# One spreading matmul per pair of heads instead of two, and the layer norms' subtract-and-scale on GpSimd instead of VectorE

## The edit

Part one: the tile `rden_parts` holds, in float32r, the high part of the reciprocals on partitions 0 to 15 of each block of 32 and the low part on partitions 16 to 31 (one VectorE instruction: high part times `lo_rows`, plus the reciprocal, where `lo_rows` is 0 or -1 by partition). The selecting matrix has ones at both places, so that one matmul per pair adds high and low part. GpSimd builds `lo_rows` with 8 more selections in the setup, and the matrix with 8 in place of 4. Part two: the subtract-and-scale of all layer norms (8 instructions for the input norm of a group, 4 for each of the three others) moves from VectorE to GpSimd, just behind GpSimd's inverse standard deviation. VectorE also waits for the setup's constants ahead of its first reciprocal.

```diff
...
         probs_all = sb("probs", [P, 4, 4, N])
         probs = probs_all[0:S]
         rden = a_f32[:, 0, :]
-        rden_hi, rden_lo = sb("rden_hi", [P, TOK], F32R), sb("rden_lo", [P, TOK], F32R)
+        rden_hi, rden_parts = sb("rden_hi", [P, TOK], F32R), sb("rden_parts", [P, TOK], F32R)
+        lo_rows = sb("lo_rows", [P, 1])
 
         xs = sb("xs", [P, 4, GB, D])
         x1, x2, x3, x_out = (xs[:, i] for i in range(4))
...
                 select(den_sel[:].rearrange("p r (a k) -> p r a k", k=4), [[-1, 4], [0, 8], [1, 4]], 0, 0, ALU.not_equal, 1.0)
                 pool.sem_inc(s_den_sel, 1)
                 pool.memset(pair_sel32[:], 0.0)
+                pool.memset(lo_rows[:], 0.0)
                 pool.memset(b2col[:], 0.0)
                 pool.memset(gate_s[:], 0.0)
                 pool.memset(vd[:], 0.0)
...
                 pool.memset(part_scale[:], 1.0)
                 step(pool.memset(disp[:], 0.0))
                 pool.sem_inc(s_zero, 1)
+
+                for k in range(4):
+
+                    select(lo_rows[:], [[0, 1]], 32 * k - 1, -1, ALU.is_ge, 0.0)
+                    select(lo_rows[:], [[0, 1]], 32 * k + 15, -1, ALU.is_ge, -1.0)
                 for q in range(4):
-
-                    select(pair_sel32[:, 2 * q:2 * q + 2, :].rearrange("p a (s n) -> p a s n", s=2),
-                           [[-64, 2], [-32, 2], [0, 64]], -q, 1, ALU.not_equal, 1.0)
+                    for part_at in (0, 16):
+                        select(pair_sel32[:, 2 * q:2 * q + 2, :].rearrange("p a (s n) -> p a s n", s=2),
+                               [[-64, 2], [-32, 2], [0, 64]], -q - part_at, 1, ALU.not_equal, 1.0)
                 step(pool.tensor_tensor(same_unit[:], ident[:, 0:M], ident[:, M:], ALU.add))
                 select(head_mask[:], [[-64, 2], [-DH1, HALF]], 0, 1, ALU.is_ge, 0.0)
                 select(head_mask[:], [[64, 2], [DH1, HALF]], DH1 - 1, -1, ALU.is_ge, 0.0)
...
                 pool.tensor_tensor(a_rs[:], a_rs[:], neg_half[:, 0:1].broadcast_to([P, 2 * GB]), ALU.pow)\
                     .then_inc(sems["a_rstd"], 1)
 
+            def n_norm(t):
+                wait(pool, "a_rstd", t, 1)
+                for b in range(GB):
+                    last = pool.tensor_scalar(x_nrm[:, b, :], x_in[:, b, :], a_mv[:, b, 0:1], a_rs[:, b:b + 1], ALU.subtract, ALU.mult)
+                last.then_inc(sems["x_normed"], 1)
+                for b in range(GB):
+                    last = pool.tensor_scalar(c_nrm[:, b, :], c_in[:, b, :], a_mv[0:S, GB + b, 0:1], a_rs[0:S, GB + b:GB + b + 1],
+                                              ALU.subtract, ALU.mult)
+                last.then_inc(sems["c_normed"], 1)
+
             def a_xb(t):
                 if not (isinstance(t, int) and t == 0):
                     wait_moved(pool, "wo", t - 1)
                 pool.tensor_tensor(xb[:], x_in[:], group(bo0_b), ALU.add).then_inc(sems["xb_ready"], 1)
 
-            def norm(t, w):
+            def norm(t, w, src):
                 wait(pool, "b_stats", t, w + 1)
                 pool.tensor_tensor(b_rs[:], b_mv[:, :, 1], eps[:, 0:1].broadcast_to([P, GB]), ALU.add).then_inc(sems["b_var"], 1)
                 wait(pool, "b_var", t, w + 1)
                 pool.tensor_tensor(b_rs[:], b_rs[:], neg_half[:, 0:1].broadcast_to([P, GB]), ALU.pow).then_inc(sems["b_rstd"], 1)
+                wait(pool, "b_rstd", t, w + 1)
+                for b in range(GB):
+                    last = pool.tensor_scalar(b_nrm[:, b, :], src[:, b, :], b_mv[:, b, 0:1], b_rs[:, b:b + 1], ALU.subtract, ALU.mult)
+                last.then_inc(sems["b_normed"], 1)
 
             def a_x1(t):
-                norm(t, 0)
+                norm(t, 0, x1)
                 wait_moved(pool, "wo", t)
                 pool.tensor_tensor(xbias[:], x1[:], group(bout_b), ALU.add).then_inc(sems["xbias_ready"], 1)
 
             def b_ln3_stats(t):
-                norm(t, 1)
+                norm(t, 1, x2)
 
             def a_gather(t):
                 wait_moved(pool, "c3T", t)
...
                 pool.tensor_tensor(xbias[:], x2[:], group(bo1_b), ALU.add).then_inc(sems["xbias_ready"], 1)
 
             def b_ln4_stats(t):
-                norm(t, 2)
+                norm(t, 2, x3)
 
             def b_gate_turn(t):
 
                 wait(pool, "dlt_ready", t, 1)
                 pool.tensor_tensor(ex[:], euler[:, 0:1].broadcast_to([P, GB]), dlt[:], ALU.pow).then_inc(sems["ex_ready"], 1)
 
-            run(pool, {"n_norm_stats": n_norm_stats, "a_setup": a_setup, "a_xb": a_xb, "a_x1": a_x1, "b_ln3_stats": b_ln3_stats, "a_gather": a_gather, "b_k1": b_k1,
+            run(pool, {"n_norm_stats": n_norm_stats, "n_norm": n_norm, "a_setup": a_setup, "a_xb": a_xb, "a_x1": a_x1, "b_ln3_stats": b_ln3_stats, "a_gather": a_gather, "b_k1": b_k1,
                        "b_ln4_stats": b_ln4_stats, "b_gate_turn": b_gate_turn})
 
         @block.vector
...
                     dve.wait_ge(s_wq_hi, 1)
                     split(wq_lo[:], wq_raw, wq_hi[:]).then_inc(s_wq_split, 1)
 
-            def n_norm(t):
-                wait(dve, "a_rstd", t, 1)
-                for b in range(GB):
-                    last = dve.tensor_scalar(x_nrm[:, b, :], x_in[:, b, :], a_mv[:, b, 0:1], a_rs[:, b:b + 1], ALU.subtract, ALU.mult)
-                last.then_inc(sems["x_normed"], 1)
-                for b in range(GB):
-                    last = dve.tensor_scalar(c_nrm[:, b, :], c_in[:, b, :], a_mv[0:S, GB + b, 0:1], a_rs[0:S, GB + b:GB + b + 1],
-                                             ALU.subtract, ALU.mult)
-                last.then_inc(sems["c_normed"], 1)
-
             def n_split(t):
                 for i, (lo, hi, n) in enumerate([(lat_lo, lat_hi, TOK), (cn_lo, cn_hi, ROWS)]):
                     wait(dve, "a_hi", t, i + 1)
...
 
             def a_rden(t, b):
                 cols_b = slice(b * N, (b + 1) * N)
+                if isinstance(t, int) and t == 0 and b == 0:
+                    dve.wait_ge(s_consts, 1)
                 wait_full(dve, ("den", b), t)
                 dve.reciprocal(rden[:, cols_b], bank(("den", b))[:, cols_b]).then_inc(moved_of(("den", b)), 1)
                 wait_moved(dve, ("den", b), t)
                 dve.tensor_copy(rden_hi[:, cols_b], rden[:, cols_b]).then_inc(sems["rden_hi_ready"], 1)
                 wait(dve, "rden_hi_ready", t, b + 1)
-                split(rden_lo[:, cols_b], rden[:, cols_b], rden_hi[:, cols_b]).then_inc(sems["rden_split"], 1)
+                dve.scalar_tensor_tensor(out=rden_parts[:, cols_b], in0=rden_hi[:, cols_b].bitcast(F32), scalar=lo_rows[:, 0:1],
+                                         in1=rden[:, cols_b], op0=ALU.mult, op1=ALU.add).then_inc(sems["rden_split"], 1)
 
             def a_spread(t, i):
                 if i == 0:
...
                     last = dve.bn_aggr(b_mv[:, b, :], b_stat[:, b, :])
                 last.then_inc(sems["b_stats"], 1)
 
-            def ln_apply(t, w, src):
-                wait(dve, "b_rstd", t, w + 1)
-                for b in range(GB):
-                    last = dve.tensor_scalar(b_nrm[:, b, :], src[:, b, :], b_mv[:, b, 0:1], b_rs[:, b:b + 1], ALU.subtract, ALU.mult)
-                last.then_inc(sems["b_normed"], 1)
-
             def split_turned(t, w):
                 wait(dve, "xt_hi_ready", t, w + 1)
                 split(xt_lo[:], bank(("xT", w)), xt_hi[:]).then_inc(moved_of(("xT", w)), 1)
-
-            def a_ln2(t):
-                ln_apply(t, 0, x1)
 
             def a_turn2(t):
                 split_turned(t, 0)
...
 
             def b_ln3_stats(t):
                 ln_stats(t, 1, x2, "down2")
-
-            def b_ln3(t):
-                ln_apply(t, 1, x2)
 
             def b_turn3(t):
                 split_turned(t, 1)
...
 
             def b_ln4_stats(t):
                 ln_stats(t, 2, x3, "o1")
-
-            def b_ln4(t):
-                ln_apply(t, 2, x3)
 
             def b_turn4(t):
                 wait(dve, "xt_hi_ready", t, 3)
...
                 wait(dve, "out_stored", t, 16)
                 residual(x_out, "down4", 3, x3).then_inc(moved_of("down4"), 1)
 
-            run(dve, {"a_weights": a_weights, "a_late": a_late, "a_late_up2": a_late_up2, "n_norm_stats": n_norm_stats, "n_norm": n_norm, "n_split": n_split, "a_q": a_q, "a_k": a_k, "a_scores": a_scores,
-                      "a_rden": a_rden, "a_spread": a_spread, "a_x1": a_x1, "a_ln2": a_ln2, "a_turn2": a_turn2, "b_down2":
-                      b_down2, "a_c3": a_c3, "b_ln3_stats": b_ln3_stats, "b_ln3": b_ln3, "b_turn3": b_turn3, "b_v1": b_v1, "b_shift": b_shift, "b_scores": b_scores, "b_probs":
-                      b_probs, "b_merge": b_merge, "b_out1": b_out1, "b_ln4_stats": b_ln4_stats, "b_ln4": b_ln4, "b_turn4":
+            run(dve, {"a_weights": a_weights, "a_late": a_late, "a_late_up2": a_late_up2, "n_norm_stats": n_norm_stats, "n_split": n_split, "a_q": a_q, "a_k": a_k, "a_scores": a_scores,
```

(6 more changed lines are left out.)

## The program it belongs to

```python
x = x + tanh(g_xattn[0]) * xattn0(layernorm(x), ctx, ...)   # 16 heads of 64, scores clipped to +-11, softmax
x = x + tanh(g_ffn[0])   * ffn0(layernorm(x), ...)          # 64 units, 16 inner relu values each
x = x + tanh(g_xattn[1]) * xattn1(layernorm(x), ctx, ...)   # 16 heads of 8, keys strided by 1, 2, 4, 8
x = x + tanh(g_ffn[1])   * moe(layernorm(x), ...)           # top 2 of 16 experts, plus a shared expert

# inside xattn0 (x is 16 x 128 x 128, ctx is 16 x 120 x 128, all float32)
lat = layernorm(latents, ln_l_w, ln_l_b)      # a second layer norm on the normed x
ctx = layernorm(context, ln_c_w, ln_c_b)
q = (lat @ Wq).reshape(b, n, H, D).transpose(0, 2, 1, 3)
k, v = split(ctx @ Wkv, 2)                    # reshaped to heads as q
attn = softmax(clip(einsum('bhnd,bhsd->bhns', q, k) * D ** -0.5, -11.0, 11.0))
out = einsum('bhns,bhsd->bhnd', attn, v).transpose(0, 2, 1, 3).reshape(b, n, INNER)
return out @ Wo + bo
```

## Where the time went without the edit

| what | before |
|---|---|
| median of 3 runs | 474.09 us (469.72 to 476.21) |
| the profiled execution's own time | 471.31 us |
| its span | 469.6 us |
| PE (TensorE matmul) busy | 408.3 us, 87% |
| DVE (VectorE) busy | 294.0 us, 63% |
| ACT (ScalarE) busy | 218.3 us, 46% |
| POOL (GpSimd) busy | 82.1 us, 17% |
| chain that ended last, by engine | PE 67%, DVE 18%, ACT 6%, issue 3%, SPq 2%, POOL 1%, DMA 1% |
| matmuls of line 1248 and of line 1249 | 32 each |
| VectorE's multiply of line 758 | 32 instructions of 682 ns |
| VectorE's subtract and scale, line 784 | 48 instructions of 400 ns, 16.2 us in all |
| TensorE's waits for the result of line 784 | 9.4 us in 6 times, the longest 4.7 us |
| TensorE's waits for the result of line 717 | 12.4 us, once |
| mean granted TensorE clock | 0.964 |

### Profiler output for the unedited kernel

How to read it: one execution, slowest core, us unless ns; L and a number is a source line. 1 busy time by engine, 2 the same in 40 slices (tenths; PEclk the granted TensorE clock), 3 DMA queues, 4 the chain that set the end, 5 groups by cost and what they waited for, 6 DMA issues and landing times.

```text
span 469.6 us, 8965 instructions
## 1 busy us (share of the span) xinstructions
PE 408.3 (87%) x3555; PEld 316.1 (67%) x3555; DVE 294.0 (63%) x915; ACT 218.3 (46%) x372; POOL 82.1 (17%) x151
## 2 busy tenths in 40 slices
PE   0689997998999999998999999989999997567497
PEld 0568786575778877576768876667779684445375
DVE  3647854375898666457888664557887664690443
ACT  2537615645555176154553367246552543243140
POOL 3861003240100123040100123030001041200100
PEclk9999997999999999999999999999999999895599
DMA  6720000200000000200000001000000000000000
GB/s 180 208 67 8 1 1 3 63 0 2 3 1 1 2 0 22 66 1 3 1 1 1 2 0 45 0 1 2 1 3 0 2 1 22 0 1 1 0 1 22
DMA packets 16704, 8.75 MB, mean 19 GB/s; under 512 B 4744, under 2 KB 16408, under 8 KB 16536
## 3 DMA queue, kind: packets, MB, share of 16 engines
q1 hardware_dynamic: 16664, 8.19, 6.3%
HBM read 7.14 MB, written 1.05 MB: 17 GB/s over the span
## 4 chain that ended last, share of the span: by engine, by line
PE 67%; DVE 18%; ACT 6%; issue 3%; SPq 2%; DMA 1%; POOL 1%; DVEq 0%
PE ps L1434 8%; PE ps L1120 8%; PE ps L1121 6%; PE ps L1124 6%; PE ps L1127 6%; PE ps L1259 4%; PE ps L1360 4%; PE ps L1238 4%; PE ps L1292 3%; PE ps L1227 3%; DVE p L856 3%; PE ps L1343 3%; DVE mx L842 3%; PE ps L1211 2%; PE ps L1426 2%
## 5 line engine op out<-in xcount | busy, mean ns | idle before, releaser
L603 POOL TENSOR_TENSOR b_rs<-b_mv,eps 128x4 f32<-128x4 f32 x12 | 2.4, 203 | 252.6 <-DVE b_mv L778 252.6
L1434 PE MATMUL ps<-down_w,hid 128*128 128x128 f32 x320 | 42.4, 281 | 0.3 <-ACT hid L1101 0.3
L1434 PEld LDWEIGHTS ps<-down_w,hid 128*128 128x128 f32 x320 | 38.1, 191 | 5.5 <-issue 4.1
L1024 ACT COPY qT<-ps 128x512 f32<-128x512 f32 x32 | 18.8, 587 | 45.7 <-PE ps L1238 45.7
L842 DVE TENSOR_REDUCE mx<-ps 128x4 f32<-128x480 f32 (+1 forms) x64 | 20.6, 385 | 23.7 <-PE ps L1343 23.6
L743 DVE TENSOR_SCALAR probs<-probs 120x512 f32<-120x512 f32 x64 | 25.8, 423 | 14.8 <-ACT probs L1018 12.4
L943 DVE TENSOR_TENSOR hid<-ps,hid 128x512 f32<-128x512 f32 x32 | 21.6, 685 | 19.8 <-PE ps L1426 19.8
L1018 ACT ACTIVATE probs<-ps 120x512 f32<-120x512 f32 x64 | 32.8, 597 | 1.9 <-PE ps L1211 1.9
L1238 PEld LDWEIGHTS ps<-probs,v 120*64 120x64 f32 x512 | 27.9, 137 | 6.7 <-issue 6.7
L1259 PE MATMUL ps<-wo_s,qT 128*128 128x128 f32 x256 | 32.3, 275 | 0.0
L1259 PEld LDWEIGHTS ps<-wo_s,qT 128*128 128x128 f32 x256 | 31.4, 191 | 1.2
(11 more groups left out here) (234 smaller groups left out, 955.2 us busy)
## 6 DMA issues: line engine op xcount, KB each, us to landing
c_in<-in_ctx_dram SPq DMA_DIRECT2D x8, 240.0 KB, 3.3
x_in<-in_x_dram SPq DMA_DIRECT2D x4, 256.0 KB, 3.0
kT<-in_L_xattn_Wkv_dram SPq DMA_DIRECT2D x1, 1024.0 KB, 8.5
hid<-in_L_ffn_w_dram SPq DMA_DIRECT2D x2, 512.0 KB, 5.4
out_dram<-xs SPq DMA_DIRECT2D x4, 256.0 KB, 2.3
kT<-in_L_xattn_Wq_dram SPq DMA_DIRECT2D x1, 512.0 KB, 6.4
wo_s<-in_L_xattn_Wo_dram SPq DMA_DIRECT2D x1, 512.0 KB, 7.4
hid<-in_L_ffn_sfc_dram SPq DMA_DIRECT2D x3, 128.0 KB, 4.3
```

Source lines behind the costliest of these rows:

```text
L1434: last = pe.matmul(bank("down4")[:, b * D:(b + 1) * D], hid[:, i, b * N:(b + 1) * N], down_w[:, i, :], start=(i == EB and b == 0), stop=(i ...
```

## On the chip

Slower: a run takes 4.2% more time than it did.

| what | before | after |
|---|---|---|
| median | 473.41 us (469.72 to 476.21, 4 runs) | 493.10 us (491.72 to 493.76, 4 runs) |
| ratio | | 1.0418, 95% interval 1.0373 to 1.0464 |
| span of the profiled execution | 469.6 us | 490.0 us |
| PE busy | 408.3 us | 414.4 us |
| DVE busy | 294.0 us | 270.1 us |

The kernel became 4.2% slower. Medians are of all runs; a ratio leaves out runs more than 1.5% above the fastest of their kernel (three of ten with the single spreading matmul alone, two of ten with the norm as a plain scaling), so it can differ from the quotient of two medians. From the page of the profile after: engines' busy time, the chain by engine, and the group of the moved instruction.

A forecast was written before the change was run, and what follows sets the result against it. It took TensorE to bound the kernel, busy 87% of the span with 67% of the chain. Terms -5.5 + 1.6 - 0.8 - 1.8 + 1.0 gave -5.5 us, from 474.09 to about 468.6 us, range 463.5 to 473.5.

The forecast's parts named there:

- the price of one normalising on GpSimd: 128x128 layer-norm normalising moved to GpSimd: 378 ns for one, an estimated 1.5 us for four, against 1.12 us on VectorE.
- group 0's norm ahead of the first feed-forward: Norm of group 0: no longer queues behind VectorE's late weight work, minus 0.8 us.
- Which norms are on the path: Four norms ahead of the experts lie on the chain: plus 0.4 us each, 1.6 us.
- The spreading matmuls: 32 matmuls removed from TensorE, 7.5 us on the chain: 1.6 us gained in group 0, 1.3 in three groups, 5.5 us.
- The start: GpSimd's setup grows by some 7.5 us, delaying constants, first input bias and second load; VectorE may stand about 1 us.
- The relief in the attention loop: Input norm leaves VectorE's queue in the attention loop: 0.9 us comes out in groups 1 and 2, 1.8 us.
- The other side: GpSimd's normalising takes twice its nearest row, setup stalls VectorE in group 0: 477 us; slower by over 2%: 0.03.

## Review

### Why the prediction was wrong

I forecast 468.6 us, a gain of 1.2%. The kernel took 493.1 us against 473.4 us before, 4.2% more. In what follows, the later norms are the three layer norms of each group behind that of its input; the last of them stands ahead of the experts. A residual is VectorE's addition of a layer's output to x; a group has four, one behind each layer.

**The main cause.** Subtracting the mean and scaling takes 792 ns per 128x128 tile on GpSimd and 400 ns in the mean (342 ns in the median) on VectorE, and six of the twelve later norms stand on the path that sets the end: TensorE's waits for them rose from 9.4 to 21.9 us. With the later norms put back on VectorE, and nothing else, the kernel took 471.7 us, a ratio of 0.9998 to the kernel before: they made 4.2%, some 20 us, of the time. With all norms left on GpSimd but most of them written as a multiplication only, at 375 ns, the ratio was 0.9995. So not the move as such made most of the loss, but the price of this form of instruction there.

**The step that failed: the price of one normalising on GpSimd.** I took 378 ns from a row of another GpSimd instruction of the same shape, which multiplied by a column and by a constant, and estimated 1.5 us for four. Four took 3.13 us. Same engine, same shape, same instruction name, other operations: a subtraction followed by a multiplication takes nearly twice what two multiplications take (804 against 446 ns, both with two columns, side by side in one run; 717 against 375 ns with a column and a constant). At the forecast's price this term of the forecast holds: I had given plus 0.4 us to each norm ahead of the experts, and with the 375 ns form on GpSimd the stretch from the residual ahead of it to the next group's first residual took 16.35 to 16.40 us in three groups, where it took 15.98 or 15.99 us before the change and 18.10 to 19.70 us after it. The Trainium skill (GPSIMD Engine Reference, 8. Key points) says that VectorE is about twice as fast at elementwise work. The trace agrees in the mean, 792 against 400 ns; where GpSimd was idle beside it, VectorE took 334 to 347 ns, so the factor is 2.3 there. The Trainium skill (GPSIMD Engine Reference, 4.1 Engine selection) says that operations with one input run at roughly line rate. The 375 ns form is close to VectorE's 342 ns, the 792 ns form is not, and there the measurement decides.

**A term that was missing: TensorE's clock.** The sum charged only the longer norm. Ahead of the experts of the first group, the four instructions cost 2.0 us more than on VectorE, but the stretch from the residual to the first expert matmul grew by 3.7 us (7.45 to 11.18): TensorE stood idle for 2.75 us ahead of the transposes, and the four transposes and the 16 matmuls of the output projection behind them took 1.6 us longer. At the same place a group later they took 1.4 us longer, and two groups later no longer at all, with the clock at 1.00, though TensorE had been idle just as long. Over the six places the norms themselves account for some 11 us of the 20: 1.6 at group 0's norm ahead of the first feed-forward (3.13 against 1.52), 2.0 at each of four norms ahead of the experts, 1.4 in the tail (3.13 against 1.70). The profiled executions with the later norms on GpSimd and on VectorE (spans of 490.0 and 469.0 us) show where the rest lies: 3 us are the slower matmuls just named, and 5.1 us lie in the tail between the second and third residual (42.37 against 35.81 us, 1.4 of it the norm), where TensorE's mean clock was 0.74 against 0.90. That the norms caused the 5.1 us is not shown: with every norm on VectorE and one spreading matmul, the profiled execution took 42.35 us there too, at a clock of 0.67.

**Which norms are on the path: right for four of six.** I named four norms ahead of the experts. With those alone back on VectorE 12.5 us came back. I had counted group 0's norm ahead of the first feed-forward as a gain of 0.8 us, because it would no longer stand behind VectorE's weight work. From its residual to the start of the norm it took 3.58 us instead of 4.02 us, a gain of 0.4; the norm itself then took 3.13 instead of 1.52 us. The tail's norm ahead of the second attention, 3.13 instead of 1.70 us, I had left out.

**The spreading matmuls: right.** I forecast that 5.5 us come out of the 7.4 us that 32 matmuls of 0.23 us take. With that part of the change alone the ratio to the kernel before was 0.9905 (0.9858 to 0.9952), some 4.5 us. Its 12 more selections in the setup cost nothing at the end.

**The start: right in mechanism, too small.** I gave it 1.0 us. The eight instructions of the first input norm hold GpSimd for 6.4 us, not 3; the load of the second group's input waits behind them, and TensorE waited 4.4 us. The input norm on GpSimd added 0.9% (a ratio of 0.9998 with it and 0.9905 without it, the later norms on VectorE in both), about 4.4 us, net of whatever it relieved in VectorE's queue.

**The relief in the attention loop: there, and not kept.** I forecast 0.9 us in each of groups 1 and 2. With only the input norm on GpSimd, the stretch from the second to the third residual took 58.11 us in the first of these two loops against 59.27 us with it on VectorE, but 59.66 against 59.25 us in the second. The trace shows why: in the second TensorE's mean clock was 0.97 and its 621 matmuls were busy for 55.51 us, against 1.00 and 53.95 us in the first. In the changed kernel the clock was 0.97 in both loops, and they took 59.88 and 59.91 us, so nothing of the relief was left. In the three profiled executions with the input norm on VectorE it was 1.00 in both. Whether the move lowered it is not shown; the third loop, which holds no input norm, ran at 0.97 in some kernels and at 1.00 in others.

**The other side was named and under-priced.** The way I gave for the time to end above was that GpSimd's normalising takes twice its nearest row, with a stall at the start. Both happened. I gave the outcome 477 us and 3 in 100, as I priced neither the slower matmuls behind longer waits nor all six places. I had put the doubling down to a busy VectorE. That was the wrong reason: the 48 instructions of the later norms took 786 to 800 ns with VectorE busy or idle.

### What to carry to other kernels

Price an instruction that moves to GpSimd by a row with the same operations and not only the same shape and name; where there is none, the range must hold a factor of two. Off the path that doesn't matter, but a norm between a residual and the next matmuls is on the path whatever the engines' shares of busy time say: an engine at 17% busy is free, not fast. A wait of TensorE that grows by 2 us can cost nearly as much again in slower matmuls behind it: here 1.6 and 1.4 us in two places, and nothing in a third.

### What the runs showed of the hardware

- GpSimd on 128 or 120 partitions x 128 float32: add or mult, then mult or add: 370 to 458 ns; subtract, then mult: 717 to 727 ns with a column and a constant, 792 to 804 ns with two columns; one single operation, subtract or mult: 606 to 610 ns. A single multiplication takes longer than two.
- A second column in place of a constant adds some 75 ns (717 to 792 ns in 48 instructions each).
- GpSimd and VectorE can slow each other. Two multiplications on GpSimd, by a column and a constant, took 533 to 560 ns and once 899 ns while VectorE clamped 120x512 tiles, and 364 to 400 ns otherwise; subtract and mult took up to 1257 ns beside such clamps. VectorE's subtract and scale took 524 to 547 ns while GpSimd ran a scaling of its own, once 827 ns beside a GpSimd addition of 128x512, and 334 to 347 ns with GpSimd idle.
- TensorE's granted clock differs between runs of one kernel, and the time with it: with the spreading part alone, four runs at a mean clock of 0.967 to 0.971 took 465.5 to 466.4 us, and two at 0.946 took 472.1 and 472.2 us.
